# A third staging buffer for the preparation loads, paid for by bf16 rotary tables

**Profile.** The page is one execution under the profiler, slowest core; times in us unless marked ns, Lnnn a source line. Parts: engine busy times, 40 slices in busy tenths (PEclk is TensorE's granted clock), DMA queues, the critical chain, the costliest instruction groups (busy, mean ns, idle before and its releaser), DMA issues.

```text
span 8749.0 us, 95985 instructions; the slowest of 8 cores (8736.9 to 8749.0 us)
## 1 busy us (share of the span) xinstructions
PE 5541.0 (63%) x27378; PEld 2697.1 (31%) x27860; DVE 1817.4 (21%) x3133; ACT 1863.5 (21%) x2482; POOL 961.0 (11%) x1540
## 2 busy tenths in 40 slices
PE   0110333598998979945354364455457979989798
PEld 0000222243443434422122222222223434434343
DVE  0001666311101010023223232223321011010100
ACT  4443333200101010011222313323431010010100
POOL 0000001110100101000111102212221101011010
PEclk9999999999998989977676585586668989989899
DMA  7777888543443424300010020010003434434344
GB/s 245 260 262 266 274 272 261 174 152 122 135 141 115 150 105 154 138 26 20 20 53 25 1 77 1 1 65 13 1 15 107 151 123 153 155 119 152 122 153 140
DMA packets 247071, 1075.91 MB, mean 123 GB/s; under 512 B 25633, under 2 KB 58402, under 8 KB 194594
## 3 DMA queue, kind: packets, MB, share of 16 engines
q0 software_dynamic: 161792, 711.01, 24.0%
q1 hardware_dynamic: 84770, 358.74, 13.0%
HBM read 962.69 MB, written 106.95 MB: 122 GB/s over the span
## 4 chain that ended last, share of the span: by engine, by line
PE 59%; DMA 11%; issue 9%; DVE 9%; ACT 8%; POOL 3%; DVEq 1%; ACTq 0%; POOLq 0%; another core or an unknown queue 0%; SPq 0%
PE PSF L502 14%; PE PSF L541 14%; PE PSF L510 14%; DMA ARF<-w 5%; POOL ARB L858 3%; PE PSG L938 3%; PE PSG L760 2%; DVE stats L429 2%; DVE ARB L322 2%; PE PSG L894 2%; PE PSB L869 2%; DVE ARF L823 2%; DMA ARF<-gsh 1%; ACT ARB L875 1%; ACT ARB L288 1%
## 5 line engine op out<-in xcount | busy, mean ns | idle before, releaser
L502 PE MATMUL PSF<-ARB 128*128 128x512 bf16 x5520 | 1279.1, 382 | 22.8 <-ACT ARB L480 10.8
L510 PE MATMUL PSF<-ARB 128*128 128x512 bf16 x5512 | 1264.1, 379 | 6.3
L541 PE MATMUL PSF<-ARB 128*128 128x512 bf16 x5512 | 1228.4, 379 | 16.5 <-DVE ARB L521 8.9
L341 PE MATMUL PSW<-idn,ARB 128*128 128x128 bf16 x2752 | 354.4, 306 | 1267.2 <-DVE ARB L328 650.4
L502 PEld LDWEIGHTS PSF<-ARB 128*128 128x128 bf16 x5632 | 554.2, 99 | 691.1 <-issue 37.6
L510 PEld LDWEIGHTS PSF<-ARB 128*128 128x128 bf16 x5632 | 551.2, 98 | 664.4
L541 PEld LDWEIGHTS PSF<-ARB 128*128 128x128 bf16 x5632 | 541.8, 98 | 658.7 <-issue 14.1
L521 DVE TENSOR_TENSOR ARB<-ARB,PSF 128x512 bf16<-128x512 bf16 x352 | 242.0, 687 | 2258.3 <-PE PSF L510 2258.3
L341 PEld LDWEIGHTS PSW<-idn,ARB 128*128 128x128 bf16 x2752 | 263.4, 137 | 1357.8 <-issue 1357.8
L517 ACT ACTIVATE ARB<-PSF 128x512 bf16<-128x512 f32 x352 | 210.2, 597 | 2160.4 <-PE PSF L502 2160.3
L869 PE MATMUL PSB<-idn,ARB 128*128 128x128 bf16 x1280 | 163.8, 301 | 710.9 <-POOL ARB L858 710.9
(11 more groups left out here) (95 smaller groups left out, 4088.7 us busy)
## 6 DMA issues: line engine op xcount, KB each, us to landing
ARB<-QW POOLq DMA_DIRECT2D x704, 512.0 KB, 3.6
ARB<-QW POOLq DMA_DIRECT2D x128, 1408.0 KB, 8.3
ARF<-gsh SPq DMA_DIRECT2D x132, 1024.0 KB, 6.2
ARF<-w SPq DMA_DIRECT2D x88, 1024.0 KB, 7.4
QW<-ARB POOLq DMA_DIRECT2D x88, 512.0 KB, 7.0
ARF<-w SPq DMA_DIRECT2D x64, 704.0 KB, 5.3
ARB<-AWQ POOLq DMA_DIRECT2D x64, 512.0 KB, 3.6
ARB<-AWO POOLq DMA_DIRECT2D x64, 512.0 KB, 3.6
```

The source lines that it names most:

```text
L341: e.transpose(PSW[:, k * 128:(k + 1) * 128], QNAT[i][:, (r0 + k) * 128:(r0 + k + 1) * 128], idn[:])
L502: e.matmul(PSF[:, q1 + 0:q1 + TT], W1S[sl][:, k * 128:(k + 1) * 128], HFM[:, k * TT:(k + 1) * TT], start=(k == 0), stop=(k == DC - 1))
L510: e.matmul(PSF[:, q2:q2 + TT], W2S[sl][:, k * 128:(k + 1) * 128], HFM[:, k * TT:(k + 1) * TT], start=(k == 0), stop=(k == DC - 1))
L541: e.matmul(PSF[:, q3:q3 + TT], W3S[sl][:, hc * 128:(hc + 1) * 128], HIDDEN[:, hc * TT:(hc + 1) * TT], start=(hc == 0), stop=(hc == FC - 1))
```

**Old kernel.**

| | us |
|---|---|
| timed, median of 2 runs (9043.52 to 9121.05) | 9082.29 |
| the profiled execution's own time | 8750.62 |
| span of its slowest core, core 2 | 8749.0 |
| PE busy | 5541.0 |
| DVE busy | 1817.4 |
| ACT busy | 1863.5 |
| POOL busy | 961.0 |

**Task.**

```python
def _quantize(w):
    gamma = jnp.mean(jnp.abs(w))
    return jnp.clip(jnp.round(w / (gamma + EPS)), -1.0, 1.0)
def _bitlinear(x, w):
    return jnp.matmul(x, _quantize(w).T)
def _L0_ffn_ref(x, w1, w2, w3):
    hidden = jax.nn.sigmoid(_bitlinear(x, w1)) * _bitlinear(x, w2)
    return _bitlinear(hidden, w3)
# x is (8, 2048, 2048); w1, w2 are (5632, 2048), w3 is (2048, 5632)
x = x + 0.5 * _L0_ffn_ref(_layernorm(x), w1, w2, w3)
x = x + _L0_attn_ref(_layernorm(x), Wq, Wk, Wv, Wo)   # causal, 16 heads, 4 kv heads, rotary on q and k
x = x + 0.5 * _L0_ffn_ref(_layernorm(x), w1, w2, w3)
```

**Change tried.**

`WS`, and with it the bf16 buffer `QNAT` behind it, has three slots instead of two, and every load of the preparation takes its slot modulo 3. The two rotary tables become bf16, in DRAM and in SBUF, which frees 8 KB per partition; `WS` takes 8 KB more, and 2 KB that nothing used is dropped from `ARF`. `SC1` and `SC2` move up behind the third slot.

```diff
-    cropec = nc.dram_tensor("cropec", [P, S], F32, kind="ExternalInput").ap()
-    cropes = nc.dram_tensor("cropes", [P, S], F32, kind="ExternalInput").ap()
+    cropec = nc.dram_tensor("cropec", [P, S], BF16, kind="ExternalInput").ap()
+    cropes = nc.dram_tensor("cropes", [P, S], BF16, kind="ExternalInput").ap()
...
-    prep_sz = 6 * PCG + 2048
+    prep_sz = 7 * PCG + 2048
...
-    ARF = nc.alloc_sbuf_tensor("ARF", [P, 2 * 2048 + 2 * 512 + 4 * 128], F32)
+    ARF = nc.alloc_sbuf_tensor("ARF", [P, 3 * 2048 + 2 * 512], F32)
...
-    ropec = nc.alloc_sbuf_tensor("ropec", [P, S], F32)
-    ropes = nc.alloc_sbuf_tensor("ropes", [P, S], F32)
+    ropec = nc.alloc_sbuf_tensor("ropec", [P, S], BF16)
+    ropes = nc.alloc_sbuf_tensor("ropes", [P, S], BF16)
...
-    WS = [ARF[:, 0:2048], ARF[:, 2048:4096]]
-    SC1 = ARF[:, 4096:4608]
-    SC2 = ARF[:, 4608:5120]
+    WS = [ARF[:, 0:2048], ARF[:, 2048:4096], ARF[:, 4096:6144]]
+    SC1 = ARF[:, 6144:6656]
+    SC2 = ARF[:, 6656:7168]
...
-    ws_tok = [None, None]
+    ws_tok = [None, None, None]
...
-    dump_junk = ARB[:, 6 * PCG:6 * PCG + 2048]
-    qn_tok = [None, None]
+    dump_junk = ARB[:, 7 * PCG:7 * PCG + 2048]
+    qn_tok = [None, None, None]
...
-                sl = ws_ctr[0] % 2
+                sl = ws_ctr[0] % 3
...
-    QNAT = [ARB[:, 0:PCG], ARB[:, PCG:2 * PCG]]
-    TTILE = [ARB[:, (2 + i) * PCG:(3 + i) * PCG] for i in range(4)]
+    QNAT = [ARB[:, j * PCG:(j + 1) * PCG] for j in range(3)]
+    TTILE = [ARB[:, (3 + i) * PCG:(4 + i) * PCG] for i in range(4)]
...
-                    i = ws_ctr[0] % 2
+                    i = ws_ctr[0] % 3
...
-        sl = ws_ctr[0] % 2
+        sl = ws_ctr[0] % 3
```

More of the change, by code:

```diff
@@ L1008, in make_consts @@
     return dict(cid=cid, ctm=ctm, cpm=cpm,
-                cropec=np.ascontiguousarray(ropec.astype(np.float32)),
-                cropes=np.ascontiguousarray(ropes.astype(np.float32)),
+                cropec=np.ascontiguousarray(ropec.astype(BF)),
+                cropes=np.ascontiguousarray(ropes.astype(BF)),
                 cmisc=cmisc, conesr=conesr)
```

**Forecast.** Loads and their consumers, with two buffers, were taken to bound the preparation; savings of 142 and 78 us made 220, cut to 190 for stretched packets, from about 9080 to 8890 us, range 8780 to 9040.

**Outcome.** New time over old: 0.9749, so faster.

| us | before | after |
|---|---|---|
| median of all timed runs | 9125.67 (10 runs) | 8813.21 (11 runs) |
| span of the profiled execution | 8749.0 | 8525.1 |
| first load of w for quantizing issued | 851.2 | 727.6 |
| first chunk of w3 quantized | 1361.8 | 1161.6 |
| first statistics of the FFN | 1639.2 | 1408.1 |

The ratio is 0.9749, with a 95% interval of 0.9725 to 0.9772: the change makes the kernel 2.5% faster. The medians hold runs that a lower granted clock on one or both dies lengthened, so the ratio compares undisturbed runs alone, and of the experiment with a fourth slot alone, whose cores had mean clocks of 0.826 to 0.839 over the whole execution and whose span was 8864.0 us, only the preparation is read, where the clock was 1.00.

What follows compares the result with a forecast made beforehand.

Steps and rivals of the forecast that it cites:

- All of it on the path: Whole preparation: every us saved counts, because the first FFN begins when the preparation has ended; 190 us expected.
- The first half: Preparation, 172 loads and 40 half-size stores: DMA share 0.92 instead of 0.75, 768 us down to about 626, 142 less.
- The second half: Quantizing part of the preparation, about 224 MB: DMA share 0.95 instead of 0.86, 823 us to about 745, 78 less.
- The term that was mis-sized: Preparation: packets stretch a little as eight cores pull on the same memory, so 190 us instead of 220.
- The DMA engines as the new limit: Preparation: with a third slot hiding consumer and fixed load part, the DMA engines limit, at shares of 0.92 and 0.95.
- The bf16 tables: Rotary multiplications: bf16 tables should give nothing, since reading ropes from PSUM or bf16 both takes 692 ns.
- The strongest way to the other side: Preparation loads: memory already gives all at 262 to 272 GB/s, landing only lengthens, about 9080 us; within 2% given 0.43.

**Why the prediction was right.**

**The main cause.** The gain of 2.5% comes from the third load slot. With two slots a load could be issued only when the consumer of the chunk two places before had ended, and the DMA engines stood partly idle: their share (the mean busy share of the core's 16 DMA engines) was 0.75 while the FFN weights were read for the sums and 0.85 while the weights w1 and w2 were quantized. With three it was 0.92 and 1.00, and the preparation ended 231.1 us earlier, of which 223.9 us arrived at the end. With the third load slot alone, all else as before, the first FFN started at 1404.8 us, with the whole change at 1408.1, with all of the change but the slot at 1626.2 and before at 1639.2. In the Trainium skill the page "DMA: Bandwidth & Descriptors", section "Rules for kernel authors", advises to issue a DMA early and wait late, since the fixed setup cost then overlaps. The trace agrees that loads issued earlier pay, by the 0.75 that became 0.92 with the preparation's loads unchanged; how much of it is setup cost no run separates.

**All of it on the path: right.** The prediction said that the first FFN begins when the preparation has ended, so that every us saved counts. Of 231.1 us 7 were lost again: 7109.8 us from the first FFN statistics to the end before, 7117.0 after. Most of these 7 lie in attention (2877.7 us between the last update of R by the first FFN and by attention, 2884.0 after). The tables are not the cause, since float32 tables with the third slot gave 2884.3 and bf16 tables with two slots 2877.2; what it is was not pursued.

**The first half, 142 us forecast, 112 measured.** The prediction's first half is the first reading of the FFN weights, for the sums of their absolute values, with the attention weights between, and it counted the 16 loads of x to the second; the first load of x came at 789.6 us before and at 677.4 after. The share came out as assumed, 0.92. What was off is the time that the packets take, which shows as the rate at a given share: at constant packets 259 GB/s at 0.75 would be 318 GB/s at 0.92, and it was 303. Here the packets did stretch by some 5%, which over 640 us is about 30 us (an estimate from these rates).

**The second half, 78 us forecast, 119 measured.** From the first load of x to the first FFN statistics it took 849.6 us before and 730.7 after; 76.6 us of the gain lie in w1 and w2, 30.9 in w3 and 11.4 in x. The share was put at 0.95 and reached 1.00 in w1 and w2, and the packets did not stretch: 271 GB/s at 0.85 would be 319 at 1.00, and it was 321.

**The term that was mis-sized.** From 142 + 78 = 220 us the prediction took 30 for packets that lengthen when eight cores pull on the same memory, which left 190. Some 30 us were lost in that way, but in the first half alone; the second half gave 41 us more than its 78, because its share reached 1.00 where 0.95 was assumed. That the 220 before the discount lies near the measured 231.1 is luck: a half 30 us too high and a half 41 too low nearly cancel. These are the slowest cores of the two executions; each core against itself, the means over all eight are 107 and 124 us.

**The forecast time.** The 8890 us were 190 less than the 9080 known then. That the median of 8813.21 us lies in the range of 8780 to 9040 says little for the mechanism, since the medians fell by 312 us (9125.67 to 8813.21), more than the 223.9 us of the profiled executions; by these the 190 is 34 us too small.

**The DMA engines as the new limit: right in part.** The prediction said that after the change the DMA engines would be what limits the preparation. For w1 and w2 it holds: 434.0 us after the change, 429.0 with a fourth load slot added, 431.8 with two PSUM tiles for the transposes instead of one and 429.4 with both, always at a share of 0.99 to 1.00 and 321 to 326 GB/s. Elsewhere the share stayed at 0.92 and something else still held the loads back. In w3 it was the one PSUM tile into which all the transposes go: with two tiles 246.5 us became 223.2. In the first half it was ScalarE's order of work. The timeline of ScalarE in the kernel after the change (start us, duration us, then the instruction, and in brackets the idle time before it; the reads of the accumulator, 0.19 us after each L288, are left out), and then the loads issued by SyncE at that time:

```profile
434.71 1.91 ACT L288 ACTIVATE ARB<-ARF 128x2048 bf16<-128x2048 f32 x1
...
442.02 1.02 ACT L345 ACTIVATE ARB<-PSW 128x1024 bf16<-128x1024 bf16 x1 [5.31 <-PE PSW L341]
444.36 1.02 ACT L345 ACTIVATE ARB<-PSW 128x1024 bf16<-128x1024 bf16 x1 [1.31 <-PE PSW L341]
445.47 1.91 ACT L288 ACTIVATE ARB<-ARF 128x2048 bf16<-128x2048 f32 x1
...
447.56 1.91 ACT L288 ACTIVATE ARB<-ARF 128x2048 bf16<-128x2048 f32 x1
...
449.66 1.91 ACT L288 ACTIVATE ARB<-ARF 128x2048 bf16<-128x2048 f32 x1
...
434.70 5.95 SPq L285 DMA_DIRECT2D ARF<-gsh  x3
447.55 0.33 SPq L313 DMA_DIRECT2D ARF<-wo  x1
```

Between 436.7 and 445.4 us ScalarE stands at the evictions of one attention chunk, whose load, cast and transposes it must await, and reads no chunk for the sums. Those then come one after another without idle time, so they had landed and sat in their slots, and no slot was free for a new load: from 440.7 to 447.5 us none was issued. A fourth load slot lengthens the buffer (the first load for quantizing came at 675.7 instead of 727.6 us, share 0.99), and a second PSUM tile shortens the halt (699.7 us, share 0.96).

**The bf16 tables: right but for some 3.5 us.** Forecast nothing; with two load slots attention took 2877.2 us with them and 2877.7 without, and the multiplication with the table ropec 692 ns either way. At the start they do give something: the first load of the preparation waits for the constants, and it is issued at 12.4 to 13.7 us on the eight cores before, at 12.1 to 13.3 with the third slot and float32 tables, and at 9.5 to 10.3 after.

**The strongest way to the other side did not happen.** The prediction's main rival was that the memory already gave all it had at 262 to 272 GB/s a core, so that a third load would only lengthen the landing. Landing did lengthen (6.2 to 8.1 us, 7.4 to 10.6), but the rate rose to 303 and 321 GB/s. The limit exists, only higher: 325 to 328 GB/s at a share of 0.99 to 1.00. In the Trainium skill the page "HBM Reference", section "Specifications (TRN2)", gives about 358 GB/s a core when both cores of a pair stream; no slice of the profile pages here exceeded 331, with loads and stores mixed, and no run tells whether the memory or the DMA engines set that number.

**What to carry to other kernels.**

Where loads pass through a few buffers, compare the DMA share with the busy share of the consumers: if none is near 1.00, the number of buffers is the first suspect, and one more buffer the test; here it brought the share from 0.75 to 0.92 and from 0.85 to 1.00, and the gain reached the end because every later stage waits for this one. At most the missing share can be won. Look for the room first in what the stage doesn't use: the slot placed in the idle part of the bf16 arena gave the whole gain without narrowing the tables. Once the share is 1.00, more slots and more PSUM tiles do nothing in that step (429 to 434 us in four kernels); where it is not, look for an engine that waits in its program order while finished chunks sit in the slots.

**What the runs showed of the hardware.**

The landing time of one 1 MB load grew with the number in flight: 6.2 us with two slots, 8.1 with three, 11.2 with four (medians while the weights are read for the sums), and the rate rose with it, 259, 303, 326 GB/s. A longer landing time is therefore by itself no sign of a slower kernel. With four slots and two PSUM tiles the slowest core, all eight running, held 325 to 328 GB/s over all three steps, for almost pure reading as for reading with half as many bytes written.

The issue of a store on GpSimd can be held up by VectorE. The 152 stores of quantized chunks kept GpSimd busy for 85.7 us before and for 114.4 us after, 564 and 752 ns each on average, for the same stores. It is not the busy DMA path: with two PSUM tiles the share in w1 and w2 was 0.99 and the 152 issues took 86.9 us. It goes with the first of VectorE's two quantizing operations (line 318). In the kernel after, every issue longer than 0.6 us, 88 of them, overlapped it, and no issue clear of it took over 0.55 us, in this kernel and in the other six. Two instructions of the kernel after, from the timelines of GpSimd and VectorE:

```profile
903.65 1.34 POOL L351 DMA_DIRECT2D QW<-ARB  x1 [4.93 <-ACT ARB L345]
...
903.58 1.29 DVE L318 TENSOR_SCALAR ARB<-ARF,thr 128x2048 bf16<-128x2048 f32 x1 [1.06 <-DMA ARF<-w]
```

The issue ends at 904.99 us, 0.12 after the operation. What this costs the kernel was not measured.
